# Linear attention: numerators, spread and denominators as small TensorE tiles, steps regrouped into nine slots, transposes drained by ScalarE

### What does this kernel compute?

```python
def _L1_conv_ref(x, w_qkv, w_dw, w_pw, w_proj, bn_gamma, bn_beta):
    DIM, HEADS = 8, 16
    ...
    def _relu_linear_att(qkv):
        ...
        q = jax.nn.relu(qkv[:, :, :DIM])
        k = jax.nn.relu(qkv[:, :, DIM:2 * DIM])
        v = qkv[:, :, 2 * DIM:]
        v1 = jnp.concatenate([v, jnp.ones_like(v[:, :, :1])], axis=2)
        vk = jnp.einsum('bhdn,bhen->bhde', v1, k)
        out = jnp.einsum('bhde,bhen->bhdn', vk, q)
        out = out[:, :, :-1] / (out[:, :, -1:] + EPS_ATT)
        return out.reshape(B, -1, H, W)
    residual = x
    qkv = jnp.einsum('oc,bchw->bohw', w_qkv, x)
    qkv_ms = jnp.concatenate([qkv, _aggreg(qkv, w_dw, w_pw)], axis=1)
    out = _relu_linear_att(qkv_ms).astype(qkv_ms.dtype)
    out = jnp.einsum('oc,bchw->bohw', w_proj, out)
    ...
    return out + residual
```

### Which lines change?

The steps nb and rb become one step nr per half. It spreads the reciprocals with two matmuls of 32 rows, one for each set, into two PSUM banks, and computes the numerators as eight 32x32 matmuls, four diagonal blocks of each set, the second set turned by one block of output partitions. `spread` and the rows of the second half of `w_proj` are turned to match. The denominators are four matmuls into four quarters, without accumulation between them. The transposes share the PSUM banks of the spread, and ScalarE drains them instead of VectorE. The steps stand at nine slots.

```diff
-SLOT = {0: [("tp", "agg", 0)], 1: [("tp", "agg", 1)], 2: [("tp", "agg", 2)], 3: [("tp", "agg", 3)],
-        5: [("vk", "agg")], 7: [("den",), ("nb", 0)],
-        8: [("tp", "base", 0)], 9: [("tp", "base", 1)], 12: [("tp", "base", 2)], 13: [("tp", "base", 3)],
-        14: [("rb", 0)], 17: [("nb", 1), ("rb", 1)], 19: [("nb", 2)], 20: [("y", 0), ("rb", 2)],
-        23: [("nb", 3), ("rb", 3)], 24: [("tp", "base", 4)], 25: [("tp", "base", 5)], 26: [("y", 1)],
-        28: [("vk", "base")]}
+SLOT = {0: [("tp", "agg", 0), ("tp", "agg", 1)], 2: [("tp", "agg", 2), ("tp", "agg", 3)], 5: [("vk", "agg")],
+        8: [("den",), ("tp", "base", 0), ("tp", "base", 1)], 10: [("tp", "base", 2), ("tp", "base", 3)],
+        14: [("nr", 0)], 18: [("y", 0), ("nr", 1)], 22: [("y", 1), ("tp", "base", 4), ("tp", "base", 5)],
+        26: [("vk", "base")]}
 BASE_STEPS = [s for g in sorted(SLOT) for s in SLOT[g] if "base" in s]
...
 EARLY = 4
-BUSY = (1, 3, 7, 8, 9, 13, 17, 23, 28, 30, 31)
+BUSY = (5, 6, 8, 9, 10, 11, 14, 15, 18, 26, 27)
 TAP_AFTER = [g for g in range(4 * NG) if g not in BUSY]
...
         densel = m.sb("densel", [C, 2, 32])
-        spread = m.sb("spread", [64, 2, C])
+        plain = m.sb("plain", [C, C])
+        spread = m.sb("spread", [C, C])
         pad = [m.sb(f"pad{u}", [C, PARTS, PAD]) for u in range(2)]
...
         ksum = m.sb("ksum", [C, 1])
-        rec = m.sb("rec", [64, CH])
+        rec = m.sb("rec", [C, CH])
         recs = [m.sb(f"recs{u}", [C, CH]) for u in range(2)]
...
         acc = [m.ps(f"acc{u}", [C, CH]) for u in range(2)]
-        tp = [m.ps(f"tp{u}", [C, 4, C]) for u in range(2)]
+        rb = [m.ps(f"rb{u}", [C, CH]) for u in range(2)]
+        tp = [bank[:, :].rearrange("p (r c) -> p r c", c=C) for bank in rb]
         vkp = m.ps("vkp", [C, CH])
-        nb = m.ps("nb", [C, CH])
-        rb = m.ps("rb", [C, CH])
+        nb = [m.ps(f"nb{u}", [C, CH]) for u in range(2)]
         dp = m.ps("dp", [C, CH])
...
                 step(g.memset(vT[:, :, :], 1.0))
-                step(g.memset(spread[:, :, :], 1.0))
-                for q in range(2):
-                    for s in range(2):
-                        v = spread[32 * q:32 * q + 32, s, :].rearrange("p (b k) -> p b k", k=HD)
-                        for sign in (1, -1):
-                            step(g.affine_select(out=v, in_=v, pattern=[[-sign, 16], [0, HD]], base=-16 * s * sign,
-                                                 channel_multiplier=sign, compare_op=ALU.is_ge, fill=0.0))
+                step(g.memset(plain[:, :], 1.0))
+                for q in range(4):
+                    v = plain[32 * q:32 * q + 32, :].rearrange("p (b k) -> p b k", k=HD)
+                    for sign in (1, -1):
+                        step(g.affine_select(out=v, in_=v, pattern=[[-sign, 16], [0, HD]], base=-16 * (q % 2) * sign,
+                                             channel_multiplier=sign, compare_op=ALU.is_ge, fill=0.0))
+                for q in range(4):
+                    turn = 32 * (q % 2)
+                    step(g.tensor_copy(spread[32 * q:32 * q + 32, turn:C], plain[32 * q:32 * q + 32, 0:C - turn]))
+                    if turn:
+                        step(g.tensor_copy(spread[32 * q:32 * q + 32, 0:turn], plain[32 * q:32 * q + 32, C - turn:C]))
                 g.sem_inc(const_ready, 1)
...
                         wait_if(pe, tp_saved, n + c - 1)
+                        if base and c == 4:
+                            wait_if(pe, recs_ready, 4 * b - 4)
+                        if not base and c < 2:
+                            wait_if(pe, recs_ready, 4 * b)
                         for r in range(lo, hi):
...
                         for h in range(2):
-                            cols = slice(h * CH, (h + 1) * CH)
-                            pe.matmul(dp[32 * h:32 * h + 32, :], den_w[u][:, :], q_base[u][:, cols], start=True, stop=False)
-                            done = pe.matmul(dp[32 * h:32 * h + 32, :], den_w[2][:, :], q_agg[:, cols], start=False, stop=True)
+                            for z, (w, q) in enumerate(((den_w[u], q_base[u]), (den_w[2], q_agg))):
+                                at = 32 * (2 * h + z)
+                                done = pe.matmul(dp[at:at + 32, :], w[:, :], q[:, h * CH:(h + 1) * CH], start=True, stop=True)
                         done.then_inc(den_ready, 1)
-                    elif kind == "nb":
-                        h, s = divmod(step[1], 2)
-                        wait_if(pe, o_ready, 4 * b + 2 * h + s)
-                        pe.matmul(nb[:, :], num_w[u if s == 0 else 2][:, :],
-                                  (q_base[u] if s == 0 else q_agg)[:, h * CH:(h + 1) * CH],
-                                  start=True, stop=True).then_inc(nb_ready, 1)
-                    elif kind == "rb":
-                        h, s = divmod(step[1], 2)
+                    elif kind == "nr":
+                        h = step[1]
                         pe.wait_ge(rec_ready, b + 1)
-                        wait_if(pe, recs_ready, 4 * b + 2 * h + s)
-                        pe.matmul(rb[:, :], spread[32 * h:32 * h + 32, s, :], rec[32 * h:32 * h + 32, :],
-                                  start=True, stop=True).then_inc(rb_ready, 1)
+                        if h == 0:
+                            pe.wait_ge(tp_saved, tp_aggregate(b, True) + 4 if last or isinstance(b, int) and b == B - 2
+                                       else tp_base(b + 2) + 4)
+                        else:
+                            pe.wait_ge(recs_ready, 4 * b + 2)
+                        wait_if(pe, o_ready, 4 * b + 2 * h)
+                        for z in range(2):
+                            at = 32 * (2 * h + z)
+                            done = pe.matmul(rb[z][:, :], spread[at:at + 32, :], rec[at:at + 32, :], start=True, stop=True)
+                        done.then_inc(rb_ready, 1)
+                        for z, (w, q) in enumerate(((num_w[u], q_base[u]), (num_w[2], q_agg))):
+                            for r in range(4):
+                                rows, out = slice(32 * r, 32 * r + 32), (r + z) % 4 * 32
+                                done = pe.matmul(nb[z][out:out + 32, :], w[rows, rows], q[rows, h * CH:(h + 1) * CH],
+                                                 start=True, stop=True)
+                        done.then_inc(nb_ready, 1)
                     else:
...
                     base = "base" in step
-                    if kind == "tp":
-                        c = step[2]
-                        p, lo, hi = fills(9 if base else 8)[c]
-                        n = tp_base(b) if base else tp_aggregate(b, last)
-                        v.wait_ge(tp_ready, n + c + 1)
-                        if p == 1:
-                            v.tensor_scalar(kT[:, lo:hi, :], tp[c % 2][:, 0:hi - lo, :], 0.0, None, ALU.max)\
-                             .then_inc(tp_saved, 1)
-                        else:
-                            v.tensor_copy(vT[:, lo:hi, 0:C], tp[c % 2][:, 0:hi - lo, :]).then_inc(tp_saved, 1)
-                    elif kind == "vk":
+                    if kind == "vk":
                         w, s = (u, 0) if base else (2, 1)
...
                         v.wait_ge(den_ready, b + 1)
-                        v.tensor_scalar(rec[:, :], dp[0:64, :], EPS_ATT, None, ALU.add).then_inc(den_read, 1)
+                        v.tensor_scalar(rec[:, :], dp[:, :], EPS_ATT, None, ALU.add).then_inc(den_read, 1)
                         v.wait_ge(den_read, b + 1)
                         v.reciprocal(rec[:, :], rec[:, :]).then_inc(rec_ready, 1)
-                    elif kind == "rb":
-                        h, s = divmod(step[1], 2)
-                        k = 4 * b + 2 * h + s
-                        v.wait_ge(nb_ready, k + 1)
-                        v.wait_ge(recs_ready, k + 1)
+                    elif kind == "nr":
+                        h = step[1]
+                        v.wait_ge(nb_ready, 2 * b + h + 1)
...
                         wait_if(v, y_mm, 2 * b + h)
-                        v.tensor_tensor(o[s][:, :], nb[:, :], recs[s][:, :], ALU.mult).then_inc(o_ready, 1)
+                        for z in range(2):
+                            v.wait_ge(recs_ready, 4 * b + 2 * h + z + 1)
+                            v.tensor_tensor(o[z][:, :], nb[z][:, :], recs[z][:, :], ALU.mult).then_inc(o_ready, 1)
...
-                def work(step, b):
-                    if step[0] == "rb":
-                        h, s = divmod(step[1], 2)
-                        k = 4 * b + 2 * h + s
-                        a.wait_ge(rb_ready, k + 1)
-                        wait_if(a, o_ready, k - 1)
-                        a.copy(recs[s][:, :], rb[:, :]).then_inc(recs_ready, 1)
+                def work(step, b, last):
+                    if step[0] == "tp":
+                        base, c = "base" in step, step[2]
+                        p, lo, hi = fills(9 if base else 8)[c]
```

(23 more changed lines are left out.)

### Where does the old version spend its time?

The page is one execution under the profiler, slowest core; times in us unless marked ns, Lnnn a source line. Parts: engine busy times, 40 slices in busy tenths (PEclk is TensorE's granted clock), DMA queues, the critical chain, the costliest instruction groups (busy, mean ns, idle before and its releaser), DMA issues. The chain is left out here.

```text
span 5305.1 us, 72474 instructions
## 1 busy us (share of the span) xinstructions
PE 4422.0 (83%) x21774; PEld 1678.8 (32%) x21775; DVE 3041.7 (57%) x5454; ACT 2105.6 (40%) x3845; POOL 1822.3 (34%) x1328
## 2 busy tenths in 40 slices
PE   5499999994699999999999999966999999565323
PEld 2133333332422222222222222223444444344222
DVE  4777777774687776767676677634000000567562
ACT  3311111114626665656565566653443344413100
POOL 1000000003727776767676777771000000303001
PEclk9799999996969999999999999987999999866655
DMA  1343344434722222322222222010000000213204
GB/s 68 73 101 88 88 103 95 90 69 159 257 37 30 32 32 30 41 31 30 31 36 31 37 31 32 7 48 35 0 0 0 0 0 0 99 44 124 78 0 138
DMA packets 208215, 295.49 MB, mean 56 GB/s; under 512 B 43943, under 2 KB 136109, under 8 KB 206525
## 3 DMA queue, kind: packets, MB, share of 16 engines
q1 hardware_dynamic: 179768, 256.87, 21.9%
q10 hardware_dynamic: 23808, 25.17, 1.3%
q0 software_dynamic: 4368, 10.07, 0.6%
HBM read 94.49 MB, written 69.73 MB: 31 GB/s over the span
## 5 line engine op out<-in xcount | busy, mean ns | idle before, releaser
L1578 DVE TENSOR_REDUCE at_mx<-at_side 128x1 f32<-128x512 f32 x2048 | 1295.0, 684 | 415.1 <-PE at_side L1481 404.2
L1652 ACT ACTIVATE at_P<-at_S 128x512 f32<-128x512 f32 x2048 | 1120.2, 599 | 749.5 <-PE at_S L1513 698.1
L1411 POOL TENSOR_TENSOR at_pairs<-at_P 128x2048 f32<-128x2048 f32 x256 | 1160.3, 4533 | 316.1 <-ACT at_P L1652 295.5
L1513 PE MATMUL at_S<-at_qo,at_ko 99*128 99x512 bf16 x2048 | 784.2, 387 | 76.0 <-ACT at_P L1652 76.0
L1481 PE MATMUL at_side<-at_ko,at_qo 96*128 96x512 bf16 x2048 | 788.8, 398 | 44.0 <-DMA at_ko<-qk 23.3
L1929 ACT ACTIVATE ff_hs<-ff_ph,ff_b 128x512 f32<-128x512 f32 x512 | 351.6, 687 | 524.0 <-PE ff_ph L1899 524.0
L1524 PE MATMUL at_num<-at_P,at_rvt 128*32 128x512 f32 x4096 | 550.1, 609 | 0.0
L1899 PE MATMUL ff_ph<-ffn_Y,ff_w 128*128 (+1 forms) x1024 | 524.3, 594 | 8.7 <-DMA ff_b<-in_b_dram 8.7
L1913 PE MATMUL ff_po<-ff_hs,ff_w2s 128*128 128x512 f32 x1024 | 522.5, 592 | 0.0
L616 PE MATMUL la_acc<-la_rep,la_wagg 128*32 128x512 f32 x4096 | 511.1, 606 | 1.2 <-DMA la_rep<-la_pad 1.2
L773 DVE SCALAR_TENSOR_TENSOR la_dwq<-la_pad,la_taps,la_dwq 128x1024 f32<-128x1024 f32 x384 | 491.7, 1280 | 7.2
(11 more groups left out here) (409 smaller groups left out, 4601.0 us busy)
## 6 DMA issues: line engine op xcount, KB each, us to landing
la_rep<-la_pad SPq DMA_DIRECT2D x512, 162.2 KB, 3.6
qk<-ap_part SPq DMA_DIRECT2D x32, 768.0 KB, 3.7
at_qo<-qk SPq DMA_DIRECT2D x192, 128.0 KB, 4.6
at_ko<-qk SPq DMA_DIRECT2D x192, 128.0 KB, 7.7
n_ln_xs<-X SPq DMA_DIRECT2D x96, 256.0 KB, 2.3
u<-ap_us SPq DMA_DIRECT2D x32, 320.0 KB, 4.0
X<-in_x_dram SPq DMA_DIRECT2D x4, 2048.0 KB, 22.1
proj<-la_y POOLq DMA_DIRECT2D x32, 256.0 KB, 2.3
```

Of the source, the lines that this page charges most:

```text
L1411: g.tensor_tensor(pairs[i % 2][:, :, :], P[a][:, :, :], P[a + 1][:, :, :], ALU.add).then_inc(pair_done, 1)
L1513: pe.matmul(S[n % RING][:, :], ko[u][:, h, j * C:(j + 1) * C], qo[u][:, h, half * CH:(half + 1) * CH], start=True, stop=True).then_inc(s_r ...
L1578: v.reduce_max(mx[:, n // 2, n % 2:n % 2 + 1], side[bank][:, :], AX.X).then_inc(side_saved, 1)
L1652: a.activation(P[k % SLOTS][:, i, :], S[(4 * k + i) % RING][:, :], ACT.Exp).then_inc(p_ready, 1)
```

### What were the times without the change?

| | us |
|---|---|
| median of three runs | 5307.86 (5302.34 to 5311.43) |
| the profiled execution | 5307.08 |
| its span in the profile | 5305.1 |
| TensorE busy, whole span | 4422.0 (83%) |
| 500 to 600 us: TensorE busy, granted clock | 100.00 of 100, 1.00 |
| 500 to 600 us: VectorE busy | 73.95 of 100 |
| 500 to 600 us: ScalarE busy | 17.31 of 100 |

### Did it help?

New time over old: 0.9876, so faster.

The changed kernel takes 5245.83 us (median of four runs, 5234.39 to 5247.19), the kernel before in the same comparison 5309.65 us: a ratio of 0.9876, 95% interval 0.9864 to 0.9889, or 63.8 us less. The profiled execution spans 5242.9 us.

What follows compares the result with a forecast made beforehand. TensorE, running without a gap, was taken to bound linear attention: 7.1 us saved less a 1.8 us wait, net 5.3 us in 14 steady batches, 74 us; with the ends, 5232 us, range 5200 to 5285 us.

Steps and rivals of the forecast that it cites:

- Tiles overlap: TensorE in linear attention, per batch: spread saves 2.1 us, numerators 2.1 us, denominators 0.9 us, as tiles run at once.
- Fewer changes of tiling: TensorE's stream, per batch: about ten runs fewer at 0.14 us save 1.4 us, perhaps 0.6 more on the full-array side.
- A new wait of 1.8 us for the last tap: Each batch, TensorE's query matmuls wait about 1.8 us for VectorE, where four taps now follow the base key-value product.
- The ends: Last batch's exposed output chain gains perhaps 5 us; GpSimd's longer set-up at the start costs 2 to 3 us.

### Why the forecast held, and the 21 us that it did not see

The time fell by 63.8 us, from 5309.65 to 5245.83 us, mainly because TensorE, which bounds linear attention, has 5.50 us less to do or to wait for in each batch: its period from query matmuls to query matmuls went from 61.63 to 56.13 us. The forecast was 5.3 us per batch and 76 us in all, 5232 us. That it came within 14 us is in part luck: periods and end gave 13.5 us more than forecast, and five turns of a loop, which the forecast left out, took back 21.1 us.

- **Tiles overlap, said the forecast, for spread, numerators and denominators.** They do. Two spread matmuls of 32 rows took one slot of 1.05 us, eight 32x32 numerators one of 1.02, the denominators went from 1.84 to 1.0 us (0.9 saved, said the forecast; no run put them back alone). The sizes were a little off: put back alone, full-width numerators cost 1.75 us per batch (2.1 forecast) and a spread that can't overlap 1.48 us (2.1 forecast).
- **Fewer changes of tiling, 2.0 us forecast for about ten.** With the transposes apart again, six more such places cost 1.71 us per batch, 0.285 each. The Trainium skill, in "TensorEngine Tiling (Array Packing)", section Tiling Modes, says that changing the tiling mode drains TensorE; the measurement is in line with that, and gives a price of 0.285 us for a change there and back. The four other places that went were put back by no run; at the same price they are worth 1.1 us (an estimate). With them the parts add up to 6.9 us per batch, where 7.35 left (5.50 and the new wait); where the other 0.4 us went is open.
- **A new wait of 1.8 us for the last tap.** It came, at 1.85 us: four taps of 1.31 us behind the base product on VectorE, against five groups on TensorE. With two taps moved to the batch's beginning the wait went, the period fell to 54.21 us and the time to 5218.36 us.
- **The ends.** The first projection, released by GpSimd, came 1.8 us later (204.02 instead of 202.26 us) and the first query matmuls 2.2 us; the forecast said 2 to 3. From the last query matmuls to the last drain of an output the chain shrank by 8.9 us (37.3 to 28.4), forecast 5.
- **What the forecast left out: five turns of TensorE's loop, 21.1 us.** The sum took the regular period for every batch. The eight small tiles raise the loop of two batches from 1564 to 1658 instructions, and at this length each jump back to its start costs time: 44 instruction packets were fetched between 440 and 1040 us where there were none, TensorE was idle for 2.3 to 2.9 us at each turn, and at four of the five the granted clock was 0.50 to 0.58 for the 3.4 us after it. The length is the cause. With full-width numerators (1562 instructions, 5249.22 us) the gaps were gone, though the wait for the last tap stayed. The kernel before with its numerators in column tiles (1660 instructions, 5317.82 us) had the gaps without any such wait. With two taps earlier and numerators in four 64x64 tiles (1594 instructions, 5196.69 us) there was no gap, and none with the batches written out (5192.31 us). The Trainium skill, in "Runtime: NRT & Kernel Launch", section Instruction fetch mechanics, says that a taken branch to code outside the current window of two code pages, of 256 instructions each, forces a fetch before execution can go on. The fetches and the idle time at the turns agree with it; the window does not, since loops of 1562 to 1594 instructions turned without a gap, with none to 5 packets in the same 600 us. The section also gives 2048 instructions as what TensorE's instruction memory holds. Here the limit for a loop lay between 1594 and 1658, and the measurement decides.

So linear attention ended 69.2 us earlier (the last drain of an output starts at 1141.98 instead of 1211.14 us): 83.6 us from the fifteen periods, the turns not counted, and 8.9 from the end, less 21.1 for the turns and 2.2 for the start. The rest of the program, which the change does not touch, took 4094.0 us in the profile before and 4100.9 in the one after; in those of the experiments it took 4094.6 to 4102.6, and 4098.8 and 4099.7 in the two on the kernel before. The 5.4 us between 69.2 and 63.8 are within that scatter; no effect of the change on the rest is shown.

That ScalarE drains the transposes mattered: with VectorE draining them, and nothing else changed, the period was 58.52 us and the time 5282.31 us, because the drains stood behind a 3.35 us reciprocal in VectorE's order and TensorE waited 2.1 us per batch for the banks.

The change with two taps earlier, and with either 64x64 numerators in the loop (5196.69 us) or TensorE's batches written out (5192.31 us), is 2.2% faster than the kernel before, where the change alone is 1.2% faster.

### What carries over to other kernels?

Where TensorE bounds a stage, count its instructions as well as its slots: small tiles that run at once cost no more time than one matmul where they stand, but they lengthen the loop, and the loop of 1658 instructions paid 2.8 to 5.9 us at every turn. Look at the instruction queue in the stretch of the loop: here the loops with 43 to 45 packets in 600 us had gaps at their turns, and those with none to 5 had not. Then try larger tiles of equal time, or write the loop out. After moving steps, follow each in-order engine from its last release to what the bottleneck waits for: two slots earlier for one product put four taps behind it.

### What did the runs show of the hardware that was not expected?

- Four 64x64 tiles do the same work in the same 1.02 us as eight 32x32 tiles, and in that one slot tiles of two sets that write the same output partitions of two different PSUM banks overlap.
- The clock's answer to a gap varies. With three taps behind the base product in the kernel before, the query matmuls waited 2.2 to 2.3 us in fifteen batches; in nine of them they then took 2.95 to 3.68 us instead of 1.98 (granted clock 0.51 over 3.4 us in the one shown), in six 1.98. After the waits of 1.85 us in the changed kernel they took 1.98 us in every batch. What tells the cases apart is open.
- Fetching code in a straight line cost nothing: with TensorE's batches written out, 35 packets in 600 us and every period but that of the last batch within 0.2 us of 54.13.
